# Decoder layer with a mixture of experts on eight cores: the down projection transposed and summed in PSUM

## The edit

Chunk by chunk the down projection is turned round: the weights of the expert are the stationary operand and g is the moving one, so the result has the model dimension on partitions and tokens along the row, and 17 of the 18 experts add up in one PSUM bank (`YT_BANK`). After the last of them the sum is copied out, transposed back by four TensorE transposes and added to `x2` once (step `Z`). The last shared expert (`is_plain`) stays in the old form in a bank of its own. The routing factor can then no longer be a scalar per partition: `comb` is transposed by TensorE (step `KT`), copied, written to DRAM and read back as one 128 x 512 tile per expert, the same row on all partitions (`spread`, 8 slots). In chunk 0 the product is one float32 matmul of 512 columns and GpSimd multiplies g by the spread factor (`X`). In chunk 1 it is three float32r matmuls of 512 columns: VectorE multiplies u by the factor, ScalarE (Silu in place of tanh) rounds g to its high part (`G`), GpSimd takes the low part (`X`), and the down weights are split likewise ahead of that (`W.6` to `W.8`). The order lists of all four engines are new.

```diff
-                    for q in range(NB):
-                        last = pe.matmul(Y_BANK[SECOND[i]][:, q * SEQ:(q + 1) * SEQ], gb[:, i % 2, q * SEQ:(q + 1) * SEQ], w_d[:, e, :], start=True, stop=True)
+                    if is_plain(i):
...
+                        for q in range(NB):
+                            last = pe.matmul(PLAIN_BANK[:, q * SEQ:(q + 1) * SEQ], gb[:, i % 2, q * SEQ:(q + 1) * SEQ], w_d[:, e, :], start=True, stop=True)
+                    elif m == 0:
...
+                        last = pe.matmul(YT_BANK[:, :], w_d[:, e, :], gb[:, i % 2, :], start=place == 0, stop=place == ALL_E - 2)
+                    else:
+                        pe.wait_ge(s.scaled, scaled_to(i))
+                        pe.matmul(YT_BANK[:, :], down_l[:, e, :], g_h[:, i % 2, :], start=place == 0, stop=False)
+                        pe.matmul(YT_BANK[:, :], down_h[:, e, :], g_l[:, i % 2, :], start=False, stop=False)
+                        last = pe.matmul(YT_BANK[:, :], down_h[:, e, :], g_h[:, i % 2, :], start=False, stop=place == ALL_E - 2)
+                if step == "Z":
+                    pe.wait_ge(s.yT_ok, c + 1)
...
                     for q in range(NB):
+                        last = transpose(Z_BANK[:, q * SEQ:(q + 1) * SEQ], yT[:, q * SEQ:(q + 1) * SEQ])
+                if step == "KT":
+                    pe.wait_ge(s.comb_ok, c + 1)
...
+                    for q in range(NB):
+                        last = transpose(T_BANK[c][0:EXPERTS, q * SEQ:(q + 1) * SEQ], comb[:, c, q, :])
 # SyncE
+            def spread(k):
...
+                sp.dma_start(slot(k), comb_rows[k // EXPERTS, k % EXPERTS].unsqueeze(0).broadcast_to([128, W])).then_inc(s.comb_in[k % SLOTS], 16)
+            def comb_out(m):
+                sp.wait_ge(s.combT_ok, m + 1)
+                sp.dma_start(comb_rows[m], combT[:, :]).then_inc(s.combT_out, 16)
+                sp.wait_ge(s.combT_out, 16 * (m + 1))
 # GpSimd
-                    pool.tensor_tensor(so_far, yw[i % 2], so_far, ALU.add).then_inc(s.acc_ok, 1)
+                if step == "X":
+                    if i < ALL_E:
...
+                        pool.tensor_tensor(gb[:, i % 2, :], held[i % HELD], slot(routed_to(i) - 1), ALU.mult).then_inc(s.scaled, 1)
...
+                        pool.tensor_tensor(g_l[:, i % 2, :], held[i % HELD], g_h[:, i % 2, :].bitcast(F32), ALU.subtract).then_inc(s.scaled, 1)
 # ScalarE
-                        for q in range(NB):
-                            last = act.activation(yw[i % 2][:, q, :], bank[:, q * SEQ:(q + 1) * SEQ], ACT.Copy, scale=comb[:, m, q, e:e + 1])
+                if step == "G":
...
+                    copy(g_h[:, i % 2, :], held[i % HELD], s.gh_ok)
+                if step == "Z":
...
+                    copy(yT[:, :], YT_BANK[:, :], s.yT_ok)
 # VectorE, chunk 1
+                    elif is_routed(i):
...
+                        dve.tensor_tensor(th[:, i % 2, :], bank_u, slot(routed_to(i) - 1), ALU.mult).then_inc(s.weighed, 1)
+                if step == "Z":
...
+                    dve.tensor_tensor(all_of, Z_BANK[:, :], all_of, ALU.add).then_inc(s.z_ok, 1)
 # orders, TensorE around chunk 1's routing: before, after
-    E.12 F.11 E.13 C4.6 C4.7 F.12 C5.6 C5.7 E.14 C6.6 F.13 C6.7 C7.6 C7.7 E.15 F.14 E.16 F.15 L3.1 E.17 R.1 F.16 E.18 E.19 F.17 E.20 F.18 F.19 E.21
+    E.13 C4.6 C4.7 F.9 C5.6 C5.7 F.10 C6.6 C6.7 KW.1 C7.6 C7.7 E.14 E.15 L3.1 F.11 R.1 E.16 E.17 F.12 F.13 F.14 F.15 KT.1 E.18 E.19 E.20 F.16 F.17
+    F.18 Z.0 E.21 E.22 F.19 F.20 E.23 E.24 F.21 F.22 E.25 E.26 F.23 F.24 E.27 E.28 F.25 F.26 E.29 E.30 F.27 F.28 E.31 E.32 F.29 F.30 E.33 E.34 F.31
```

More of the change, by code:

```diff
@@ L69 @@
 THIRDS = 3
+SLOTS = 8
+HELD = 4
+H_TWO, U_TWO = 5, 13
 def steps(table):
@@ L91 @@
[L91 to L94, removed]
@@ L106 @@
+    G.34 E.35 Z.1
 """)
 POOL_ORDER = steps("""
[L109 to L111 removed]
@@ L112 @@
-    F.20 F.21 F.22 F.23 F.24 F.25 F.26 F.27 F.28 F.29 F.30 F.31 F.32 F.33 F.34
-""")
-SECOND = [i >= ALL_E and i % 2 for i in range(CHUNKS * ALL_E)]
+    MS.0 A0.0 A0.1 A0.2 A3.0 A0.3 A4.0 MK.0 MK.1 A3.1 MK.2 XB.0 XB.1 XB.2 M.0 A4.1 XK.0 M.1 A3.2 A3.3 MK.3 A4.2 M.2 MK.4 A4.3 MK.5 W.0 M.3 N2.0 N2.1
+    XW.0 XW.1 W.1 C6.0 M.4 W.2 C6.1 W.3 N3.0 N3.1 M.5 XW.2 N2.2 N2.3 M.6 XW.3 C6.2 C6.3 MK.6 N3.2 N3.3 W.4 W.5 W.6 XB.3 M.7 N2.4 N2.5 X.1 X.2 MK.7
+    C6.4 XW.4 XW.5 X.3 X.4 X.5 N3.4 X.6 C6.5 N3.5 W.7 X.7 X.8 X.9 N2.6 N2.7 XW.6 X.10 X.11 C6.6 C6.7 XW.7 N3.6 N3.7 W.8 X.12 X.13 X.14 X.15 X.16 X.18
@@ new lines, with is_routed, is_plain, routed_to @@
+    X.19 X.20 X.21 X.22 X.23 X.24 X.25 X.26 X.27 X.28 X.29 X.30 X.31 X.32 X.33 X.34
+""")
+H_SECOND = [i >= H_TWO and i % 2 for i in range(CHUNKS * ALL_E)]
+U_SECOND = [i >= U_TWO and i % 2 for i in range(CHUNKS * ALL_E)]
+def is_routed(i):
+    return EXPERT_ORDER[i % ALL_E] < EXPERTS
+def is_plain(i):
+    return i % ALL_E == ALL_E - 1
+def routed_to(i):
+    return sum(is_routed(k) for k in range(i + 1))
+def scaled_to(i):
+    return sum(is_routed(k) if k < ALL_E else not is_plain(k) for k in range(i + 1))
@@ L118, in count, with weighed_to @@
+def weighed_to(i):
+    return sum(is_routed(k) for k in range(ALL_E, i + 1))
 def count(name, order, step):
@@ L164, in __init__ @@
         self.r_ps, self.r_ok, self.comb_ok = sem("r_ps"), sem("r_ok"), sem("comb_ok")
-        self.h_ps, self.u_ps, self.th_ok, self.a_ok = sem("h_ps"), sem("u_ps"), sem("th_ok"), sem("a_ok")
-        self.g_ok, self.y_ps, self.ys_ok, self.acc_ok, self.out_ok = sem("g_ok"), sem("y_ps"), sem("ys_ok"), sem("acc_ok"), sem("out_ok")
+        self.combT_ps, self.combT_ok, self.combT_out = sem("combT_ps"), sem("combT_ok"), sem("combT_out")
+        self.comb_in = [sem(f"comb_in{k}") for k in range(SLOTS)]
+        self.h_ps, self.u_ps, self.th_ok, self.a_ok, self.weighed = sem("h_ps"), sem("u_ps"), sem("th_ok"), sem("a_ok"), sem("weighed")
+        self.g_ok, self.gh_ok, self.scaled, self.y_ps = sem("g_ok"), sem("gh_ok"), sem("scaled"), sem("y_ps")
+        self.yT_ok, self.z_ps, self.z_ok, self.out_ok = sem("yT_ok"), sem("z_ps"), sem("z_ok"), sem("out_ok")
         self.dve_step, self.len_ok, self.twice_ok, self.eps_ok, self.rs_ok, self.of_head_ok, self.mk_ok, self.last_ok = sem("dve_step"), sem("len_ok"), sem("twice_ok"), sem("eps_ok"), sem("rs_ok"), sem("of_head_ok"), sem("mk_ok"), sem("last_ok")
@@ L219, in decoder @@
         w_d = sb("w_d", [128, ALL_E, DM])
+        down_h, down_l = sb("down_h", [128, ALL_E, DM], F32R), sb("down_l", [128, ALL_E, DM], F32R)
         mhalf, mone = sb("mhalf", [128, QB]), sb("mone", [128, 1])
-        xl = sb("xl", [SEQ, BATCH, DM])
+        with nc.sbuf_tensor("xl", [SEQ, BATCH, DM], F32) as xl, nc.sbuf_tensor("PT", [128, 2, W], F32) as PT:
+            pass
+        g_l, g_h = sb("g_l", [128, 2, W], F32R), sb("g_h", [128, 2, W], F32R)
         xb = xl
@@ L275, in decoder, with slot @@
         act_a = th
-        yw = [t[:, :].rearrange("p (b d) -> p b d", b=NB) for t in (qr, kr)]
+        g_two, yT = sb("g_two", [128, 2, W]), sb("yT", [128, W])
+        held = (qr[:, :], kr[:, :], g_two[:, 0, :], g_two[:, 1, :])
+        combT = sb("combT", [EXPERTS, W])
+        slots = stack_sb[1][:, :, :, :].bitcast(F32)
+        def slot(k):
+            return slots[:, k % SLOTS * 2:k % SLOTS * 2 + 2].rearrange("p h k t -> p (h k t)")
         pS, pT, pV, pX0, pX1, pH, pU, pY = (ps(n) for n in ("pS", "pT", "pV", "pX0", "pX1", "pH", "pU", "pY"))
@@ L290, in third, with before @@
             return slice(i % THIRDS * ALL_E // THIRDS, (i % THIRDS + 1) * ALL_E // THIRDS)
-        def before(e):
-            same = [k for k in range(e) if SECOND[k] == SECOND[e]]
+        def before(e, second):
+            same = [k for k in range(e) if second[k] == second[e]]
             return same[-1] if same else None
@@ L376, in _ @@
             sp.dma_start(w_d[:, :, :], down).then_inc(s.down_in, 16)
-            sp.wait_ge(s.acc_ok, ALL_E)
+            def spread(k):
+                if k < SLOTS:
+                    sp.wait_ge(s.t_ps, 2 * QUARTER_UNITS)
+                elif k < SLOTS + EXPERTS:
+                    sp.wait_ge(s.scaled, k - SLOTS + 1)
+                else:
+                    sp.wait_ge(s.weighed, k - SLOTS - EXPERTS + 1)
+                sp.dma_start(slot(k), comb_rows[k // EXPERTS, k % EXPERTS].unsqueeze(0).broadcast_to([128, W])).then_inc(s.comb_in[k % SLOTS], 16)
[3 more added lines that the diff above has]
+                sp.wait_ge(s.combT_out, 16 * (m + 1))
+            comb_out(0)
+            for k in range(EXPERTS):
+                spread(k)
+            comb_out(1)
+            for k in range(EXPERTS, EXPERTS + SLOTS):
+                spread(k)
+            sp.wait_ge(s.last_ok, 1)
             sp.dma_start(out_c[0], x2[:, 0:NB, :]).then_inc(s.out_ok, 16)
-            sp.wait_ge(s.last_ok, 1)
+            for k in range(EXPERTS + SLOTS, 2 * EXPERTS):
+                spread(k)
+            sp.wait_ge(s.last_ok, 2)
```

(135 more changed lines are left out.)

78 lines of the change are left out of this document (42 added, 36 removed).

## The computation

```python
x = x + self_attention(layernorm(x))
x = x + cross_attention(layernorm(x), ctx, lens)
t = layernorm(x).reshape(-1, 128)                 # 1024 tokens per core
logits = t @ router_w.T                           # 16 experts
...                                               # 4 of 16 picked per token, from 2 of 4 groups
combine = (one_hot(topk_idx) * tw[..., None]).sum(1)          # (tokens, 16), mostly 0
h = einsum('td,edf->etf', t, gate_w)
u = einsum('td,edf->etf', t, up_w)
y = einsum('etf,efd->etd', silu(h) * u, down_w)
routed = einsum('etd,te->td', y, combine)
shared = (silu(t @ sh_gate_w) * (t @ sh_up_w)) @ sh_down_w    # width 256: two more "experts"
x = x + routed + shared
```

## The kernel as it stood

| | before |
|---|---|
| median of 3 runs | 185.01 us (184.55 to 185.33) |
| span of the profiled execution, slowest core | 182.5 us |
| PE busy (TensorE matmul) | 165.5 us, 91% |
| DVE busy (VectorE) | 134.2 us, 74% |
| ACT busy (ScalarE) | 117.2 us, 64% |
| POOL busy (GpSimd) | 99.5 us, 55% |
| mean granted TensorE clock, over the cores | 0.985 to 0.996 |

### One profiled run, no edit

One profiled execution on the slowest core, in us unless ns is written; L12 is line 12 of the kernel. 1 busy time (PEld: TensorE's weight loads), 2 busy tenths in 40 slices (PEclk: granted clock), 3 DMA queues, 4 the chain that ended last, 5 costly groups with the idle time before them and its releaser, 6 DMA issues.

```text
span 182.4 us, 3978 instructions; the slowest of 8 cores (181.2 to 182.5 us)
## 1 busy us (share of the span) xinstructions
PE 165.5 (91%) x1365; PEld 134.4 (74%) x1365; DVE 134.2 (74%) x351; ACT 117.2 (64%) x302; POOL 99.5 (55%) x138
## 2 busy tenths in 40 slices
PE   7978989989979888889999999999895999999972
PEld 6768866758757657568769878788785788888862
DVE  0898977998799988979745577869799745557451
ACT  2756894867846645465787867585670667777680
POOL 1375764853784874004666843968240385554482
PEclk9999999999999999999999999999998799999998
DMA  4845568593049000000000000000001000000002
GB/s 123 197 131 136 141 160 226 149 221 133 22 110 266 10 7 0 5 0 0 2 5 0 0 4 2 0 0 4 0 0 57 2 0 4 0 0 2 0 4 59
DMA packets 10748, 9.95 MB, mean 55 GB/s; under 512 B 1808, under 2 KB 10320, under 8 KB 10320
## 3 DMA queue, kind: packets, MB, share of 16 engines
q1 hardware_dynamic: 10032, 9.20, 19.4%
q10 hardware_dynamic: 696, 0.49, 0.8%
HBM read 5.99 MB, written 0.52 MB: 36 GB/s over the span
## 4 chain that ended last, share of the span: by engine, by line
PE 60%; DVE 18%; issue 8%; POOL 6%; ACT 6%; DVEq 0%; ACTq 0%; POOLq 0%
PE pY L994 11%; PE pV L994 4%; PE pV L911 4%; PE pV L798 4%; DVE mx L667 3%; PE pH L981 3%; PE pS L868 3%; PE pT L897 3%; PE pX L791 3%; POOL xw L474 3%; PE pH L983 3%; PE pH L982 3%; PE pU L983 2%; PE pU L981 2%; PE pU L982 2%
## 5 line engine op out<-in xcount | busy, mean ns | idle before, releaser
L474 POOL TENSOR_TENSOR xw<-qr,xw 128x512 f32<-128x512 f32 x18 | 23.1, 1284 | 35.5 <-ACT qr L585 18.0
L994 PE MATMUL pY<-w_d,xn1T 128*128 128x128 f32 x216 | 28.9, 277 | 0.6 <-ACT kr L583 0.5
L994 PEld LDWEIGHTS pY<-w_d,xn1T 128*128 128x128 f32 x216 | 27.3, 192 | 2.8 <-issue 1.7
L771 DVE SCALAR_TENSOR_TENSOR th<-th,pH 128x512 f32<-128x512 f32 x27 | 18.5, 684 | 13.2 <-ACT th L567 12.9
L474 POOL TENSOR_TENSOR xw<-kr,xw 128x512 f32<-128x512 f32 x17 | 21.9, 1287 | 8.4 <-ACT kr L583 6.6
L667 DVE TENSOR_REDUCE mx<-pS 128x4 f32<-128x512 f32 x32 | 21.9, 684 | 4.2 <-PE pS L868 4.1
L527 ACT ACTIVATE PT<-pT 128x512 f32<-128x512 f32 x32 | 19.1, 597 | 8.6 <-PE pT L897 6.8
L583 ACT ACTIVATE qr<-pY,comb 128x128 f32<-128x128 f32 x64 | 18.3, 372 | 6.0 <-PE pY L994 5.9
L567 ACT ACTIVATE th<-pH 128x512 f32<-128x512 f32 x27 | 16.3, 604 | 8.3 <-PE pH L983 8.1
L777 DVE SCALAR_TENSOR_TENSOR xn1T<-th,pU 128x512 f32<-128x512 f32 x27 | 18.5, 686 | 1.3 <-PE pY L994 0.4
L897 PE MATMUL pT<-stacks 120*128 120x128 bf16 x128 | 15.1, 219 | 0.7 <-ACT PT L527 0.6
(11 more groups left out here) (183 smaller groups left out, 417.3 us busy)
## 6 DMA issues: line engine op xcount, KB each, us to landing
stacks<-split SPq DMA_DIRECT2D x24, 128.0 KB
gate_raw<-gate_dram SPq DMA_DIRECT2D x1, 1152.0 KB, 8.1
up_raw<-up_dram SPq DMA_DIRECT2D x1, 1152.0 KB, 9.1
w_d<-down_dram SPq DMA_DIRECT2D x1, 1152.0 KB, 7.6
xl<-x_dram SPq DMA_DIRECT2D x4, 128.0 KB, 5.0
ctxs<-ctxT_dram SPq DMA_DIRECT2D x1, 480.0 KB, 7.4
stacks<-bias_rows_dram SPq DMA_DIRECT2D x3, 128.0 KB
out_dram<-xw SPq DMA_DIRECT2D x1, 256.0 KB, 2.7
```

Of the source, the lines that this page charges most:

```text
L474: pool.tensor_tensor(so_far, yw[i % 2], so_far, ALU.add).then_inc(s.acc_ok, 1)
L771: dve.scalar_tensor_tensor(act_a[:, i % 2, :], th[:, i % 2, :], 1.0, H_BANK[SECOND[i]][:, :], ALU.add, ALU.mult).then_inc(s.a_ok, 1)
L994: last = pe.matmul(Y_BANK[SECOND[i]][:, q * SEQ:(q + 1) * SEQ], gb[:, i % 2, q * SEQ:(q + 1) * SEQ], w_d[:, e, :], start=True, stop=True)
```

## Measured

The kernel now needs 5.6% more time.

| | before | after |
|---|---|---|
| median, 5 runs each | 184.75 us (184.55 to 185.33) | 195.61 us (194.10 to 196.39) |
| ratio | | 1.0555, 95% interval 1.0512 to 1.0597 |
| span of the slowest core | 182.5 us | 193.8 us |
| spans of the cores | 181.2 to 182.5 us | 188.2 to 193.8 us |

The change costs 10.9 us; the forecast was 183.5 us.

What follows compares the result with a forecast made beforehand. TensorE was taken to bound the kernel nearly everywhere that experts run. The terms -3.4 (down projections), +0.9 (chunk 0's factor transposes) and +1 (chunk 1's routing) gave -1.5 us: 183.5 us, range 180.0 to 187.0.

Steps and rivals of the forecast that it cites:

- TensorE bounds, so ScalarE's freed time is off the path: Where experts run: TensorE busy 19.62 of 20 us from 80 us, so dropping ScalarE's four scaled copies per expert mostly gains nothing.
- Three float32r passes instead of four float32 matmuls save 17 x 0.20 = 3.4 us in chunk 1: Chunk 1's down projections: 0.69 us each instead of 0.89 us, taking off 3.4 us over 17 experts.
- Four transposes cost 0.89 us, like four float32 matmuls of 128 columns: Four added groups, factors and sum of each chunk, 0.89 us each; only chunk 0's factor group, in the dense part, adds 0.9 us.
- The last transpose back, Z.1, lies in the tail and is about even: Tail: with its VectorE add it replaces 1.15 us of ScalarE and 1.28 us of GpSimd, so about even.
- Two transfers at 2 to 2.7 us each: Chunk 1's factors: transpose, copy, DRAM write and read back take 6 to 7 us before the first routed expert frees its bank.
- Three experts' gate and up (E.18 to E.20), three down projections (F.16 to F.18) and a transpose back (Z.0) cover about 7.5 us of the round trip; the transpose of the factors, KT.1, waits for the whole routing chain; I add 1 us: Chunk 1's routing, called the weak place: other TensorE work covers about 7.5 us, the factor transpose waits; plus 1 us.
- Chunk 0's routing was given 0.9 us: Chunk 0's factor transposes stand in TensorE's dense part: plus 0.9 us.
- The strongest other side: At the routing TensorE idles 3 us more, the clock drops, matmuls take twice as long: about 187 us; slower overall given 0.25.

## Afterwards

### Why the prediction was wrong

The prediction said 183.5 us (180.0 to 187.0), faster by 1.5 us; measured was 195.61 us against 184.75 us.

The main cause is a dependence that the kernel before did not have. There the routing factor of a token was applied by ScalarE after the down projection, so that TensorE never waited for it, and the routing of a chunk could take its time beside the first experts. In the new form it must be multiplied in before the down projection, and it gets there by a transpose, a copy, a write to DRAM and a read of 256 KB per expert. With that wait taken from chunk 1 alone (weighted by chunk 0's factors) the kernel took 191.2 us instead of 195.6 us. With the orders of the kernel before up to chunk 1's routing, the new form took 197.3 us with both waits, 191.4 us with chunk 0's alone, and 184.3 us with neither. So chunk 1's wait is worth 4.4 us in the new orders and 5.9 us in the old ones, chunk 0's is worth 7.2 us in the old orders, and both together 13.0 us there; the new orders win back 1.7 us of it.

How chunk 0's wait and the new orders share the 6.8 us that the change still loses with chunk 1 freed is open, as no run takes chunk 0's wait away and keeps the new orders. There TensorE hardly stands for chunk 0's products (0.7 us in all on one core). The attention runs ahead instead (its last softmax exponent at 100.9 us instead of 106.8 us) and the experts of chunk 0 start later: gate and up of the first, E.0, at 76.3 us instead of 72.2 us, of which 2.8 us are more idle time of TensorE ahead of it, where no factor is needed yet.

Point by point:

- "TensorE bounds, so ScalarE's freed time is off the path": right. ScalarE's busy time fell by 18.6 us and nothing came of it.
- "Three float32r passes instead of four float32 matmuls save 17 x 0.20 = 3.4 us in chunk 1": right for the matmuls. Two experts take 4.16 us in the chain of a core at full clock after the change (154.22 to 158.38 us) and took 4.53 us before, so 17 experts save 3.1 us. But with neither wait the kernel was only 0.5 us faster than before (184.27 against 184.77 us), so most of it was lost elsewhere; 1.0 us of that is the tail, in the next point but one, and the rest was not traced.
- "Four transposes cost 0.89 us, like four float32 matmuls of 128 columns": too much. They took 0.44 to 0.47 us in chunk 0's and chunk 1's way back, 0.61 us for the factors of chunk 1. The Trainium skill, "TensorE: Matmul & The Clock Gate", Terms, lists a transpose mode of weight loads and matmuls that is four times faster for float32. The trace does not show the mode; transposes came out faster than float32 matmuls by 0.89 / 0.47 = 1.9, and that factor is the one to count with here.
- "The last transpose back, Z.1, lies in the tail and is about even": too low by 1.0 us. It left out that the last routed expert's g now passes ScalarE (0.64 us) and GpSimd (1.29 us, and 1.25 us more until TensorE is released) before its down projection. From the last gate and up matmul to the end of the span it took 6.65 to 6.76 us before and 7.6 to 7.7 us after, on every core.
- "Two transfers at 2 to 2.7 us each": the write took 1.6 us, the reads 3.6 to 8.3 us, 6.0 us in the median, as eight of 256 KB are issued at once. The price was read from the output's row, one transfer on an idle queue, which has 2.7 us; the 2 us is not in that row.
- "Three experts' gate and up (E.18 to E.20), three down projections (F.16 to F.18) and a transpose back (Z.0) cover about 7.5 us of the round trip; the transpose of the factors, KT.1, waits for the whole routing chain; I add 1 us": this is the step that failed for chunk 1. The cover itself held: once E.18 had started, TensorE's longest wait up to 186 us was 0.8 us on any core. What was mis-sized is the wait of KT.1. In the list of TensorE it stands ahead of E.18, and the routing on VectorE takes 131.9 to 140.4 us; the work that TensorE had left for that time, E.16, E.17 and F.12 to F.15, was done at 137.7 us. TensorE stood for 2.8 us, and from 142 to 146 us it ran at a clock of 0.57, which costs 1.7 us: 4.5 us instead of 1 us, and 4.4 us came back when nothing waited for chunk 1's routing.
- Chunk 0's routing was given 0.9 us, for its transposes, and no wait at all. This is the larger part of the failure: it has the same chain, and freeing it gave 7.2 us with the old orders, where TensorE had stood 2.8 us for the first weighted product and 2.1 us for the bank that the transpose of the factors borrows, each with a stretch at a low clock behind it. The prediction looked for the new dependence only where TensorE had idled before.
- The strongest other side, "TensorE idles 3 us more at the routing, the clock drops, 187 us", named the right mechanism, and for chunk 1 about its size (2.8 us of standing, 1.7 us of clock). It left out chunk 0.

A smaller part is the clock. In the profiled execution TensorE of cores 2, 3, 6 and 7 was granted 0.81 of full speed from 150 us to the end, and these cores ended at 192.6 to 193.8 us; the other four had full clock there and ended at 188.2 to 191.2 us. On these four the stretch from E.21 to the last gate and up matmul took 34.9 us, on the others 30.7 to 31.3 us. For the slowest core less of it counts: the run with no core's mean below 0.968 took 194.1 us, two with a core below 0.95 took 195.6 us, so about 1.5 us. No stretch at 0.81 showed up with chunk 1's reads left out (193.5 us), nor with a one-pass float32 down projection (196.8 us), nor without the wait for chunk 1 (191.2 us). Nor did one in the two kernels that keep the whole computation and change only the orders (200.2 and 197.3 us), nor in the one with neither wait, which has the reads and the three passes. So none of reads, passes or waits alone brings it about; what of these it hangs on was not settled. The Trainium skill, "TensorE: Matmul & The Clock Gate", Seeing it yourself, tells of a peak-current limiter that takes a whole die to 13/16 of the clock once three of its cores run dense matmuls. That is 0.8125, the level seen here (0.81); but two cores of each die had it and the other two did not, and in the kernel before the same stretch, just as dense (10.00 of 10 us busy), ran at 1.00 on all eight. The measurement decides: dense matmuls on four cores of a die were not enough here.

Not separated either: how the 2.2 us that chunk 1's reads cost split between latency and this clock.

### What to carry to other kernels

Before moving a factor from behind a product to in front of it, ask when the factor is ready, not what its multiplication costs: list for each chunk what the bounding engine can do between the last input of the routing and the first use of its result, and compare with the whole chain, transfers at their loaded price included. A dependence that an order can hide in one place comes back in another if the work of the bounding engine is used up; an experiment that feeds the consumer with stale data (the same transfers, the same products) prices it. And see to it that such an experiment does not start its transfers earlier than the real ones: in front of a small urgent transfer they cost 5 us here.

### What the runs showed of the hardware

- After a stand of TensorE of 2 to 3 us there is mostly a stretch at half clock (1.2 GHz): behind the 2.8 us wait at 138 us the windows of core 0 show 0.57 from 142 to 146 us, which costs 1.7 us. With the old orders and both waits, cores 2 and 5 stood twice and were at half clock for 10.2 us between 145 and 160 us. So an idle stretch costs more than its length.

```profile
138.00:142.00 4.00, 1.43 (x8) 0.96 (x9) 3.44 (x20) 0.87 (x2) 0.17 (x1) 1.00 0.00 0
142.00:146.00 4.00, 4.00 (x12) 2.98 (x11) 2.07 (x3) 3.20 (x5) 1.20 (x2) 0.57 0.34 109
```

- A third level of the granted clock, 0.81, on four of eight cores, from the same moment (150 us) to the end of the dense stretch, in one profiled execution of the change; no other kernel's profile shows it.
- A row of 2 KB read from DRAM to all 128 partitions takes 3.6 us at best, 6.0 us in the median and 8.3 us at worst, with the first eight issued at once.
